# Context scores of two groups around the first transposes, scores in halves of 64 rows, and three second-choice scatters ahead of the expert blocks

## The edit

Groups 4 and 5 each get a context load of their own, the first of them ahead of the tokens of groups 2 and 3. A tile's scores are made as two 64x64 products, each written to its own half of the partitions. Score 4 comes after `apply_scores(1)`, the identity of score 5 right behind it, and one tile of score 5 after each of the first four transposes, where matmuls on zeros stood. `keep_warm(8)` becomes `keep_warm(3)`, the three inside the transposes go, `keep_warm(2)` becomes `keep_warm(1)`. `positions(0)` moves behind score 6 and `shared_up(3)`. GpSimd does three of the 16 late second-choice scatters before `scatter_y(0)`.

```diff
+    AHEAD_OF_BLOCKS = 3
+    CTX_LOADS = ((0, 1), (1, 2), (2, 4), (4, 5), (5, 6), (6, 8))
...
             def load_context(i):
-                a, b = LOADS[i]
+                a, b = CTX_LOADS[i]
...
             sp.wait_ge(x_in[1], 16)
+            load_context(3)
             load_tokens(2)
+            load_context(4)
             sp.dma_start(sw1[:, :], sw1T).then_inc(sw_in, 16)
-            load_context(3)
+            load_tokens(3)
             sp.dma_start(sw2[:, :], sw2T).then_inc(sw2_in, 16)
-            load_tokens(3)
-            load_context(4)
+            load_context(5)
             load_tokens(4)
...
+            pool.wait_ge(slots_done, GROUPS + 1)
+            for g, t in later[:AHEAD_OF_BLOCKS]:
+                scatter_x(g, t, 1)
             for b in range(USED):
                 scatter_y(b)
-                if b == 0:
-                    pool.wait_ge(slots_done, GROUPS + 1)
-                if b < len(later):
-                    g, t = later[b]
+                if b + AHEAD_OF_BLOCKS < len(later):
+                    g, t = later[b + AHEAD_OF_BLOCKS]
                     scatter_x(g, t, 1)
...
+            def score_tile(g, t):
+                for half in range(P // S):
+                    at = t * P + half * S
+                    k_s = kT[:, g * GW + at:g * GW + at + S]
+                    last = pe.matmul(ps_s[g][half * S:(half + 1) * S, at:at + S], k_s, k_s, start=False,
+                                     stop=(t == G - 1), skip_group_check=True)
+                if t == G - 1:
+                    last.then_inc(s_psum, 1)
+
+            def score(g):
+                start_score(g)
                 for t in range(G):
-                    k_t = kT[:, tile(g, t)]
-                    last = pe.matmul(ps_s[g][:, t * P:(t + 1) * P], k_t, k_t, start=False, stop=(t == G - 1),
-                                     skip_group_check=True)
-                last.then_inc(s_psum, 1)
+                    score_tile(g, t)
...
                     last = pe.transpose(ps_n[:, t * P:(t + 1) * P], n[:, g * G + t, 0:D], ident[:, :])
-                    if g == 0 and t < G - 1:
-                        keep_warm(1)
+                    if g == 0:
+                        score_tile(5, t)
...
             apply_scores(1)
-            keep_warm(8)
+            score(4)
+            start_score(5)
+            keep_warm(3)
             transpose_n(0)
-            keep_warm(2)
+            keep_warm(1)
             logit_strips(0)
             shared_up(0)
             logits(0)
             shared_up(1)
-            score(4)
             apply_scores(2)
-            score(5)
             shared_up(2)
-            positions(0)
             score(6)
             shared_up(3)
+            positions(0)
             score(7)
```

More of the change, by code:

```diff
@@ L110, in flamingo_gated_moe @@
     load_of = [next(i for i, (a, b) in enumerate(LOADS) if a <= g < b) for g in range(GROUPS)]
+    CTX_LOADS = ((0, 1), (1, 2), (2, 4), (4, 5), (5, 6), (6, 8))
+    ctx_load_of = [next(i for i, (a, b) in enumerate(CTX_LOADS) if a <= g < b) for g in range(GROUPS)]
     stack = ExitStack()
@@ L230, in flamingo_gated_moe @@
         x_in = [sem(f"x_in{i}") for i in range(len(LOADS))]
-        ctx_in = [sem(f"ctx_in{i}") for i in range(len(LOADS))]
+        ctx_in = [sem(f"ctx_in{i}") for i in range(len(CTX_LOADS))]
         sw_in = sem("sw_in")
@@ L1100, in _, with start_score @@
         def _(pe):
-            def score(g):
-                pe.wait_ge(ctx_in[load_of[g]], 16)
+            def start_score(g):
+                pe.wait_ge(ctx_in[ctx_load_of[g]], 16)
                 if g == 0:
```

## What the kernel has to compute

```python
n1 = layernorm(x)
s  = (ctx @ ctx.T) * tril          # per sequence, 64 x 64, no softmax
x  = x + tanh(g0) * (n1 + s @ n1)
n2 = layernorm(x)
shared = silu(n2 @ sw1.T) @ sw2.T  # hidden width 512
top2, idx = top_k(n2 @ gate.T, 2)  # of 8 experts
x  = x + tanh(g1) * (shared + sum_k softmax(top2)_k * expert_idx_k(n2))
```

## Where the time went without the edit

| what | us |
|---|---|
| median of 3 runs | 232.91 (232.91 to 233.21) |
| the profiled execution's own time | 232.85 |
| its span, first to last instruction | 231.0 |
| TensorE busy | 224.4 (97%) |
| GpSimd busy | 147.8 (64%) |
| ScalarE busy | 132.9 (58%) |
| VectorE busy | 118.0 (51%) |

### Its profile

One profiled execution on the slowest core, in us unless ns is written; L12 is line 12 of the kernel. 1 busy time (PEld: TensorE's weight loads), 2 busy tenths in 40 slices (PEclk: granted clock), 3 DMA queues, 4 the chain that ended last, 5 costly groups with the idle time before them and its releaser, 6 DMA issues.

```text
span 231.0 us, 5895 instructions
## 1 busy us (share of the span) xinstructions
PE 224.4 (97%) x1679; PEld 195.6 (85%) x1679; DVE 118.0 (51%) x546; ACT 132.9 (58%) x303; POOL 147.8 (64%) x178
## 2 busy tenths in 40 slices
PE   7989999999999999999999988999999999999995
PEld 3937866777767789999999977999999999999884
DVE  6997997877775488996213202211221022268205
ACT  2656687598565555655565554556545655566530
POOL 4772784767777777777777777777545454555610
PEclk9999999999999999999999999999999999999999
DMA  6999120211125895858764136677767777999732
GB/s 236 267 415 351 36 66 17 64 51 54 64 70 151 234 302 172 228 157 219 194 206 133 63 92 206 199 221 239 231 198 223 217 246 224 245 383 372 270 119 91
DMA packets 30189, 43.45 MB, mean 188 GB/s; under 512 B 4960, under 2 KB 16480, under 8 KB 29904
## 3 DMA queue, kind: packets, MB, share of 16 engines
q1 hardware_dynamic: 24976, 32.87, 47.2%
q0 software_dynamic: 4320, 9.41, 11.2%
q10 hardware_dynamic: 864, 0.80, 1.1%
HBM read 30.45 MB, written 12.62 MB: 186 GB/s over the span
## 4 chain that ended last, share of the span: by engine, by line
PE 91%; DMA 2%; POOL 2%; DVE 1%; issue 1%; SPq 1%; ACT 1%; DVEq 0%
PE bank L1350 26%; PE bank L1329 25%; PE bank L1176 11%; PE bank L1189 11%; PE bank L1303 3%; PE bank L1123 3%; PE bank L1113 3%; PE bank L1196 2%; PE bank L1130 2%; PE bank L1397 2%; PE bank L1386 1%; PE bank L1140 1%; DMA expert_rows<-n,slot 1%; POOL y_rows L552 1%; DMA x_ring<-expert_rows 1%
## 5 line engine op out<-in xcount | busy, mean ns | idle before, releaser
L552 POOL DMA_INDIRECT y_rows<-y,dest x71 | 69.1, 974 | 39.0 <-ACT y L726 28.9
L526 POOL DMA_INDIRECT expert_rows<-n,slot x64 | 63.6, 993 | 26.9 <-issue 18.3
L1350 PE MATMUL bank<-w,hT 128*128 x568 | 74.5, 275 | 0.0
L1329 PE MATMUL bank<-xT,w_ring 128*128 128x128 f32 (+1 forms) x432 | 74.2, 309 | 0.1
L1350 PEld LDWEIGHTS bank<-w,hT 128*128 128x128 f32 x568 | 71.3, 192 | 1.6
L720 ACT ACTIVATE hT<-bank 128x512 f32<-128x512 f32 x71 | 42.5, 598 | 36.8 <-PE bank L1329 36.8
L1329 PEld LDWEIGHTS bank<-xT,w_ring 128*128 128x128 f32 x432 | 59.3, 192 | 2.2 <-issue 0.3
L1017 DVE COPY xT<-bank 128x512 f32<-128x512 f32 (+2 forms) x19 | 12.4, 652 | 74.1 <-PE bank L1303 74.1
L726 ACT ACTIVATE y<-bank,gate 128x128 f32<-128x128 f32 x71 | 26.1, 368 | 21.2 <-PE bank L1350 19.9
L1189 PEld LDWEIGHTS bank<-sw,sT 128*128 128x128 f32 x224 | 27.4, 192 | 5.3 <-issue 5.0
L1176 PE MATMUL bank<-nT,sw 128*128 128x512 f32 x56 | 28.6, 608 | 0.0
(11 more groups left out here) (154 smaller groups left out, 203.7 us busy)
## 6 DMA issues: line engine op xcount, KB each, us to landing
w_ring<-in_w1T SPq DMA_DIRECT2D x54, 256.0 KB, 3.5
x_ring<-expert_rows SPq DMA_DIRECT2D x37, 72.5 KB, 2.1
x_ring<-expert_rows SPq DMA_DIRECT2D x17, 145.0 KB, 3.9
w<-in_w2T SPq DMA_DIRECT2D x2, 1024.0 KB, 12.3
kT<-y_rows SPq DMA_DIRECT2D x8, 256.0 KB, 7.2
nT<-y_rows SPq DMA_DIRECT2D x7, 256.0 KB, 4.3
out<-xres SPq DMA_DIRECT2D x7, 256.0 KB
kT<-in_ctxT SPq DMA_DIRECT2D x3, 512.0 KB, 7.4
```

The costliest lines, as they stand in the source:

```text
L526: pool.indirect_dma_start(out=x_dram[:, :], out_offset=bass.IndirectOffsetOnAxis(ap=slot[:, i, k:k + 1], axis=0), in_=n[:, i, :], in_offse ...
L552: pool.indirect_dma_start(out=y_dram[:, :], out_offset=bass.IndirectOffsetOnAxis(ap=dest[:, b:b + 1], axis=0), in_=y[:, j], in_offset=None ...
L1329: last = pe.matmul(ps_up(b)[:, j * width:(j + 1) * width], w1_ring[:, w % W_RING, c * P:(c + 1) * P], xT[:, s % X_SETS, i * P:i * P + widt ...
L1350: last = pe.matmul(ps_y(b), hidden(b, c), w2[:, ds(at + c * D, D)], start=(c == 0), stop=(c == HC - 1))
```

## Measured

New time over old: 0.9884, so faster.

The changed kernel takes 231.28 us (median of 20 runs, 229.46 to 233.26) beside 233.2 for the kernel before in the same rounds (20 runs); the ratio is 0.9884, 95% interval 0.986 to 0.9908. It is faster by 1.2%, which is 45% of what was forecast: 228.6, with a range that ended at 230.3. The profiled execution took 230.99 us, span 229.3 (before 232.85 and 231.0). The times of the kernel before fall in two groups in every set of rounds, near 233 and near 235 us, in the later rounds at a mean granted clock of 0.998 to 1.0 and mostly 0.993, so that its median moves from 233.2 to 234.84 and ratios from different rounds can't be compared; set the times beside each other instead.

The account below looks back on a forecast made before the run. The prediction took TensorE's time on the chain of waits as the bound: 232.85 less 2.47 (stall at block 34) less 1.75 (front) gives 228.6 us, range 227.6 to 230.3.

Parts of the forecast that it names:

- front: Kernel start through the scores: 1.75 us of 2.2 + 0.4 reach the end; rival of little front gain, 229.7, chance 0.17.
- the scatter's part in it: Block 34: stage 2's last scatter has 13 outputs ahead, not 16, so it and the loads start 3.79 us earlier.
- the output ring: ScalarE's output 25 needs output 13 landed: 0.5 us to spare, cost 0; 0.6 us lost if landing took 4.5.
- the second choices: GpSimd's wait for them now stands ahead of output 0; placed at 85.06 + 0.18, reached only at 91.08: costs nothing.
- the clock: TensorE stays at 2.4 GHz; the slower rival had it fall to 1.2 GHz at 11.5 to 16.3, chance 0.02.
- the loads: SyncE's new load order at the start: cost 0, nil margin for group 5's context, first transposes still at 14.0.
- TensorE is nearly all of it, so the sum is about TensorE's time on that chain: Whole kernel: the chain of waits is nearly all TensorE, so gains are summed as TensorE's time.
- The wait goes as a whole, 2.47 us: Block 34's four transposes: their wait for loads vanishes, 2.90 to 0.43 us, saving 2.47.
- 1.3 us to spare: Block 34: last transpose could go at 135.5, TensorE wants the first at 136.8.
- The second rival: Block 34's stall stays in part, by the y ring or a longer first load: 0.6 to 1.2 us back, chance 0.12.
- I carry 0.1: First transposes with short tiles between: fourth slips 0.2 us by slots (0 to 0.5), of which 0.1 was carried on.
- The short score: A score in 64-column pairs: eight rounds of 0.056, 0.45, plus 0.23 changing over, 0.68 against 0.89, 0.21 less.

Follow-up runs that it names:

- whole tiles: Changed kernel with each score tile made as one 128 by 128 product again instead of two 64 by 64: 229.53 us, ratio 0.9819.
- both forms: Changed kernel with score 5's tiles in full form, other scores short, first warm-up in 64-column pieces: 229.13 us, ratio 0.9772.
- before with pieces: Kernel before with its first warm-up cut into 64-column pieces, 112 more TensorE records: 236.96 us beside 234.84, ratio 1.0099.

## Looking back

### Why the prediction was wrong

By the profiled execution the time is 2.39 us over the forecast (230.99 against 228.6), and its parts are 0.55 of front, 0.56 of stall, 1.40 of tail, less 0.15 outside the span (2.36; the rest is rounding).

- **Right**: the cause of the stall and the scatter's part in it (3.79, to 0.01 us; the scatter starts 4.98 sooner and not 5 to 6 only because the front gave less); no loss on the output ring, no wait for the second choices; the clock; the loads early enough (the first transposes at 14.00). The stall's true size was 2.66, the 2.47 of the sum and the tails left for the range.
- **The step that failed most is one that isn't there: the path behind the last output scatter, put at nothing without a reason.** "TensorE is nearly all of it, so the sum is about TensorE's time on that chain", and the sum then took every microsecond of TensorE for one of the end. No chain was followed behind the last output scatter, though the row for it was in the trace: VectorE's last `L1073` waited 0.34 us for TensorE, so 0.34 us of slack was all that the chain from scatter to load to add had. Measured: TensorE 3.10 ahead, the end 1.7, so 1.40 lost. The chain alone would not have hurt much, as it moves with TensorE (5.95 to 6.26 without a fetch and a long scatter). The fetch did: 1.35 of the 1.40. No row of before shows that a fetch would land there, so its size could not have been forecast; but the path had no term in the sum and no room in the range.
- **"The wait goes as a whole, 2.47 us"**: true where no load came late enough to matter (2.66 in all eight other kernels that have the scatters ahead), 1.91 with one at 133.98. "1.3 us to spare" was reckoned from the landing of before; the fourth load then came 1.8 later behind its first issue. The second rival, a stall that stays in part, had its size (0.67 of 0.6 to 1.2) but not its cause.
- **"I carry 0.1"** for the slip, in spite of an own 0.2 from the slots, because "`nT` goes through one evacuation either way": 0.41. A transpose with its changing over takes 0.26 and the pair 0.27, 0.53 against 0.45 in my sum and 0.38 of slot.
- **The short score**: 0.90 with its identity in the sum; 0.92 measured, and 0.1 more in what follows, so 0.07 is saved (1.89 against 1.96) and not 0.21. What failed is the eight rounds of 0.056, 0.45 together: the 16 products took 0.61; the changing over, 0.09 in the identity and 0.10 behind, was near the 0.23 of the sum. With the slip it makes `place(0)` 22.88 and not 22.4, and most of what the front fell short (1.19 for 1.75) goes with that: the product that `place(0)` waits for starts at 22.66 in the changed kernel, 22.33 with whole tiles and 22.25 with both forms, and the down blocks are 1.19, 1.46 and 1.56 ahead. The Trainium skill (TensorEngine Tiling (Array Packing), section Tiling Modes) says that a change of tiling mode drains TensorE. I had weighed that too lightly: each tile between transposes has two changes beside it, and the run with whole tiles, whose strips are back at 16.27, shows that the slip is all of this kind.
- **What stays open**: why the fourth load came 1.66 us later (136.05 against 134.39) for a fetch of 0.92; what besides the number of records sets a fetch's place; and whether the four runs of the changed kernel at 229.46 to 230.15 are those in which the last fetch missed the scatter. Their distance of 1.2 us from the others fits; none of them is the profiled one.

### What to carry to other kernels

When an edit changes the number of an engine's instructions, its instruction packets can move in time all the way to the end, and each holds one DMA engine for 0.9 us or more; a scatter that was waited for and crossed one was late by 1.15 to 2.0 us here. So look up the instruction packets beside each landing that sets a wait, before and after, and test an unexpected loss by adding instructions that do nothing: here that told 2 us apart from the change's own worth. And before you carry a gain to the end of a kernel, follow that end back along every chain that has little slack, the DMA's too, and not only along the busiest engine.

### What the runs showed of the hardware

- A 16 KB instruction packet takes 0.88 us of a DMA engine at the least, 1.08 in the middle and 2.62 at the most (189 packets of twelve kernels); a 4 KB scatter packet that waited for none takes 0.156. The packet of a scatter that stood behind a fetch began within 0.02 us of its end, in six kernels of six.
- The last fetch of six kernels began at the same place of the program, 126 records before TensorE's last, although their records number 4121 to 4185.
- 64-column float32 products in the two halves of the array: 16 in 0.61 us, with about 0.1 more for each change of form. Whole, the same tiles take 0.89 (eight products).
- In the profiled execution of before TensorE kept its full clock through the old stall (2.90 us at block 34); in that of before with pieces it fell to the lower level for about 3.4 us behind a stall whose first transpose came 1.1 later and which ended 0.8 later.
- The same kernel start got the upper level at 5.33 us in one profiled execution and at 7.19 in another, and the second was up to 0.89 us late for it.
- In the warm-up 64 bf16 products of 64 columns took 3.41 us, eight of 512 columns 3.39: the same columns, the same time.
